# A three-stage decoder block: values weighed per batch in 32-row column tiles, softmax after the turn, first FFN layer amid attention

### Which function is being tuned?

```python
x = _layernorm(x + recurrence(x))          # conv of 4 taps, two gates, a scan over time, times gelu(x @ w_y)
# attention: q from x, k and v from ctx (77 tokens, 96 channels), 16 heads of 8
attn = jnp.einsum('bhqd,bhkd->bhqk', q, k) * scale
attn = jnp.clip(attn, -CLAMP, CLAMP)
attn = jax.nn.softmax(attn, axis=-1)
o = jnp.einsum('bhqk,bhkd->bqhd', attn, v).reshape(B, Nq, Cq)
x = _layernorm(x + o @ Wo + bo)
W1 = einsum('k,kir,kro->io', softmax(fc1_logits), fc1_A, fc1_B)    # 128 x 512
W2 = einsum('k,kir,kro->io', softmax(fc2_logits), fc2_A, fc2_B)    # 512 x 128
x = _layernorm(x + gelu(x @ W1) @ W2)
```

### What does the change do?

- Scores are computed negated (keys are scaled by -SCALE), in five matmuls into three banks: six heads, six heads, four heads. Maximum, subtraction and limit become minimum, subtraction and a maximum with zero, in two parts (12 heads, 4 heads), and three buffers take the shifted scores. The limit at zero goes from DVE and ACT to ACT (872 columns) and POOL (the other 360).
- PE turns the shifted scores, not the probabilities: 12 transposes a turn (four heads' 308 rows in three pieces), four to a bank of a ring of three banks. ACT takes the exponential on the way out of PSUM, in three pieces of 512 columns, so the copies fall away.
- The values are weighed once a batch (twice for the last): 12 matmuls, 512 columns wide, each with 32 columns of weights that go to a column tile of 32 PSUM rows: three heads of eight channels and their sums in one bank, the fourth head in another.
- Turning back, dividing, projecting and the second layer norm go by batch (half a batch at the end). W2 is composed in 16 matmuls of 512 columns with b2 as weights, and then turned, all of it ahead of the weighing.
- The first FFN layer of batch 0 is placed in turn 12, and the second one of batch 0 as far as its first half at turn 14.
- Square roots are taken as exp(0.5 ln x), which leaves one table set for exp and ln; three of the four first layer norms' root steps go from POOL to ACT and DVE, the gating product from POOL to DVE.

The lists of all five engines are written out in a new order; of them only parts are shown.

```diff
+GC = D // NG
+GT = 3
+KTL = NG * GT
+CH = 4
+NC = KTL // CH
+NZ = 3
+CAPS = 2 * QUAD + 2 * P
+ZW = (NG - 1) * QUAD + 3 * M + P
+UNITS = ((0, 0, TPB), (1, 0, TPB), (2, 0, TPB), (3, 0, TPB // 2), (3, TPB // 2, TPB // 2))
+LATER = {10: [("ln2", 0)], 12: _hidden(0), 14: [("ln2", 1)],
+         15: [*_hidden(1), ("ln2", 2), *_hidden(2), ("ln2", 3), *_hidden(3), ("ln2", 4), *_hidden(4)]}
...
-        vhat = sb("vhat", [P, B, 2, RT, HH, VC])
+        vhat = sb("vhat", [P, B * NG, GT, GC])
...
+        MB, DB = bank[6], bank[7]
+        def ring(use):
+            return bank[3 + RING[use] % 3]
+        def pair(u):
+            return (MB, DB) if u < NUN - 1 else (bank[0], bank[1])
...
+        S_PARTS = (((0, 0, 4, 0, 0), (1, 0, 2, 0, 4), (1, 2, 2, 1, 0), (2, 0, 4, 1, 2)), ((3, 0, 4, 2, 0),))
...
             for b in range(1, B):
                 sp.wait_ge(s_qh, b)
                 sp.wait_ge(s_ql, b)
                 if b >= 2:
-                    sp.wait_ge(s_sps, TPB * (b - 1))
+                    sp.wait_ge(s_sps, 2 * TPB * (b - 1))
...
+            def compose_w2(k):
...
+                last = mm(MB, b2s[:, k], a2[:, k], start=(k == 0), stop=(k == KT - 1))
...
+            def scores(t, part):
...
+                if t >= 1:
+                    pe.wait_ge(s_z, 2 * (t - 1) + part + 1)
+                for g, head, n, k, at in S_PARTS[part]:
+                    last = mm(bank[k][:, at * M:(at + n) * M], qs[:, b % 2, g, (t % TPB) * P:(t % TPB + 1) * P],
+                              ks[:, b, g, head * M:(head + n) * M], start=True, stop=True)
+                last.then_inc(s_sps, 1)
...
+            def turn_scores(t, c):
+                pe.wait_ge(s_c1 if c == 2 else s_c0, t + 1)
...
+                o = wait_ring(("piece", NC * t + c))
+                for n in range(CH):
+                    g, j = divmod(CH * c + n, GT)
+                    lo = g * QUAD + (j * P if j < 2 else 3 * M)
+                    last = nc.tensor.transpose(o[:, n * P:(n + 1) * P], z[:, t % NZ, lo:lo + P], idn[:])
+                last.then_inc(s_ptps, 1)
-                for i in range(RT):
-                    last = mm(AT[:, f * P:(f + 1) * P], vhat[:, t // TPB, f, i].rearrange("p h c -> p (h c)"),
-                              ptb[:, f, i * P:(i + 1) * P], start=(i == 0), stop=(i == RT - 1))
-                last.then_inc(s_ot, 1)
+            def weigh_values(u, j):
+                b, first, n = UNITS[u]
+                if j == 0:
+                    pe.wait_ge(s_pt, NC * (TPB * b + first + n))
...
                 for g in range(NG):
+                    last = mm(pair(u)[j == 2][g * GC:(g + 1) * GC, 0:n * P], vhat[:, NG * b + g, j],
+                              pT[b % 2][:, GT * g + j, first * P:(first + n) * P], start=(j != 1), stop=(j != 0))
...
+            turn_scores(7, 0)
+            turn_scores(7, 1)
+            turn_scores(7, 2)
+            project(0)
+            scores(9, 0)
+            scores(9, 1)
+            weigh_values(1, 0)
+            weigh_values(1, 1)
+            weigh_values(1, 2)
+            turn_scores(8, 0)
+            turn_scores(8, 1)
+            turn_scores(8, 2)
+            turn_out(1)
+            scores(10, 0)
...
             def cap(t):
-                act.wait_ge(s_z, t + 1)
-                z = zb[t % 2][:, HALF:2 * HALF]
-                fn(z, z, ACT.Relu, scale=-1.0).then_inc(s_zn, 1)
+                act.wait_ge(s_z, 2 * t + 2)
+                zz = z[:, t % NZ, 0:CAPS]
+                fn(zz, zz, ACT.Relu).then_inc(s_c0, 1)
...
+            def probs(t, c):
+                n = NC * t + c
+                b = t // TPB
                 act.wait_ge(s_ptps, n + 1)
...
+                fn(pT[b % 2][:, CH * c:CH * (c + 1), at:at + P],
+                   ring(("piece", n)).rearrange("p (i t) -> p i t", t=P), ACT.Exp, scale=-1.0).then_inc(s_pt, 1)
...
+            def shift_scores(t, part):
...
+                v.scalar_tensor_tensor(
+                    z[:, t % NZ, lo:lo + k * n * M].rearrange("p (k h m) -> p k h m", k=k, m=M), score_part(part), CLAMP,
+                    heads(mc, part).unsqueeze(3).to_broadcast([P, k, n, M]), ALU.min, ALU.subtract).then_inc(s_z, 1)
-            def cap_scores(t):
...
-                v.tensor_scalar(zb[t % 2][:, 0:HALF], zb[t % 2][:, 0:HALF], 0.0, None, ALU.min).then_inc(s_zc, 1)
...
+            def cap(t):
+                pool.wait_ge(s_z, 2 * t + 2)
+                zz = z[:, t % NZ, CAPS:H * M]
+                g.tensor_scalar(zz, zz, 0.0, None, ALU.max).then_inc(s_c1, 1)
```

More of the change, by code:

```diff
@@ L287, in _ @@
             sp.wait_ge(s_vt, 1)
[L288 to L291, removed]
+            for i, row, key, n in VR_CUTS:
+                sp.dma_start(vr[row:row + n, i], vt[key:key + n]).then_inc(s_vr, 16)
             for b in range(1, B):
@@ L384, in compose_w2, with compose_w1 @@
[L384 to L400, removed]
+            def compose_w1(k):
+                if k == 0:
+                    pe.wait_ge(s_a1w, 1)
+                    pe.wait_ge(s_kl, 1)
+                if k % (KT // 2) == 0:
+                    pe.wait_ge(ld["b1a" if k == 0 else "b1b"], 16)
+                last = mm(MB, a1[:, k], b1s[:, k], start=(k == 0), stop=(k == KT - 1))
+                if k == KT - 1:
+                    last.then_inc(s_w1ps, 1)
@@ new lines, in turn_out, with turn_attention @@
+            def turn_out(u):
+                n = UNITS[u][2]
+                pe.wait_ge(s_ots, u + 1)
+                for k in range(2):
+                    for i in range(n):
+                        last = nc.tensor.transpose(pair(u)[k][:, i * P:(i + 1) * P], oab[:, k, i * P:(i + 1) * P], idn[:])
+                last.then_inc(s_opt, 1)
+            def turn_attention(u):
+                pe.wait_ge(s_on, u + 1)
+                for i in range(UNITS[u][2]):
+                    last = nc.tensor.transpose(pair(u)[0][:, i * P:(i + 1) * P], on[:, i * P:(i + 1) * P], idn[:])
+                last.then_inc(s_onps, 1)
@@ new lines, in project, with turn_ln2 @@
+            def project(u):
+                pe.wait_ge(s_ont, u + 1)
+                for i in range(UNITS[u][2]):
+                    last = mm(pair(u)[1][:, i * P:(i + 1) * P], onT[:, i * P:(i + 1) * P], w[:, W_O], start=True, stop=True)
+                last.then_inc(s_rps, 1)
+            def turn_ln2(u):
+                b, first, n = UNITS[u]
+                pe.wait_ge(s_x2n, u + 1)
+                o = wait_ring(("ln2", u))
+                for i in range(n):
+                    last = nc.tensor.transpose(o[:, i * P:(i + 1) * P], x2n[:, b * TPB + first + i], idn[:])
+                last.then_inc(s_x2tps, 1)
@@ new lines, in _ @@
+            gate_x(0)
+            branch_y(3)
+            gate_a(0)
+            gate_a(1)
+            gate_x(1)
+            values()
+            gate_x(2)
+            gate_x(3)
+            gate_a(2)
+            gate_a(3)
+            compose_w1(0)
+            compose_w1(1)
+            compose_w1(2)
+            compose_w1(3)
+            compose_w1(4)
+            compose_w1(5)
+            compose_w1(6)
+            compose_w1(7)
+            compose_w1(8)
+            compose_w1(9)
@@ new lines, in _ @@
+            turn_r1(0)
+            compose_w1(10)
+            compose_w1(11)
+            compose_w1(12)
+            compose_w1(13)
+            compose_w1(14)
+            compose_w1(15)
+            turn_r1(1)
+            turn_ln1(0)
+            turn_r1(2)
+            compose_w2(0)
+            stack_q0(0)
+            stack_q0(1)
+            stack_q0(2)
+            stack_q0(3)
+            compose_w2(1)
+            compose_w2(2)
+            compose_w2(3)
+            scores(0, 0)
+            scores(0, 1)
@@ new lines, in _ @@
+            compose_w2(4)
+            turn_ln1(1)
+            turn_r1(3)
+            compose_w2(5)
+            compose_w2(6)
+            scores(1, 0)
+            project_q(1)
+            compose_w2(7)
+            compose_w2(8)
+            scores(1, 1)
+            compose_w2(9)
+            turn_ln1(2)
+            turn_scores(0, 0)
+            compose_w2(10)
+            scores(2, 0)
+            scores(2, 1)
+            turn_scores(0, 1)
+            turn_scores(0, 2)
+            project_q(2)
@@ new lines, in _ @@
+            turn_scores(1, 0)
+            compose_w2(11)
+            turn_scores(1, 1)
+            scores(3, 0)
+            scores(3, 1)
+            turn_scores(1, 2)
+            turn_ln1(3)
+            compose_w2(12)
+            turn_scores(2, 0)
+            turn_scores(2, 1)
+            project_q(3)
+            turn_scores(2, 2)
+            scores(4, 0)
+            scores(4, 1)
+            compose_w2(13)
+            turn_scores(3, 0)
+            turn_scores(3, 1)
+            turn_scores(3, 2)
@@ new lines, in _ @@
+            compose_w2(14)
+            compose_w2(15)
+            scores(5, 0)
+            scores(5, 1)
+            turn_w2()
+            turn_scores(4, 0)
```

(309 more changed lines are left out.)

1131 lines of the change are left out of this document (603 added, 528 removed).

### What does the profiler show before the change?

One profiled execution on the slowest core, in us unless ns is written; L12 is line 12 of the kernel. 1 busy time (PEld: TensorE's weight loads), 2 busy tenths in 40 slices (PEclk: granted clock), 3 DMA queues, 4 the chain that ended last, 5 costly groups with the idle time before them and its releaser, 6 DMA issues.

```text
span 179.1 us, 3294 instructions
## 1 busy us (share of the span) xinstructions
PE 163.3 (91%) x1088; PEld 129.8 (72%) x1088; DVE 131.4 (73%) x287; ACT 121.8 (68%) x236; POOL 75.2 (42%) x141
## 2 busy tenths in 40 slices
PE   0999949999986999999999999999999999999970
PEld 0345315445757889799999999999999863866870
DVE  0589997989549869999999999999982230327393
ACT  2689999910581889778888888888888477152200
POOL 0006389548993799932222222222222240213051
PEclk9999996999999999999999999999999999999998
DMA  4999999910341034343003420000000000010123
GB/s 99 239 326 436 401 448 417 428 68 5 106 134 53 2 92 103 86 103 87 5 13 69 101 60 4 0 0 4 0 4 0 0 2 4 0 31 29 33 59 88
DMA packets 8001, 18.53 MB, mean 103 GB/s; under 512 B 1857, under 2 KB 4289, under 8 KB 7216
## 3 DMA queue, kind: packets, MB, share of 16 engines
q1 hardware_dynamic: 7984, 18.32, 31.0%
HBM read 12.81 MB, written 1.05 MB: 77 GB/s over the span
## 4 chain that ended last, share of the span: by engine, by line
PE 60%; DVE 20%; ACT 7%; POOL 5%; issue 3%; DMA 2%; SPq 1%; POOLq 0%; DVEq 0%
PE ps L483 18%; PE ps L470 8%; DVE x L850 7%; PE ps L380 7%; PE ps L456 6%; PE ps L587 6%; PE ps L605 5%; PE ps L397 3%; POOL rs L1111 2%; PE ps L516 2%; DMA lg<-in_logits 2%; DVE kst L870 2%; ACT x1p L692 2%; DVE mx L921 2%; ACT qs L703 1%
## 5 line engine op out<-in xcount | busy, mean ns | idle before, releaser
L483 PE MATMUL ps<-b1s,vhat 128*72 128x128 f32 x320 | 40.2, 273 | 0.0
L483 PEld LDWEIGHTS ps<-b1s,vhat 128*72 128x72 f32 x320 | 35.4, 143 | 0.0
L1110 POOL TENSOR_SCALAR ve<-mv 128x1 f32<-128x1 f32 (+1 forms) x20 | 4.2, 210 | 52.4 <-DVE mv L974 48.5
L921 DVE TENSOR_REDUCE mx<-ps 128x16 f32<-128x1232 f32 x16 | 23.0, 1438 | 1.5 <-PE ps L456 0.4
L730 ACT COPY b1s<-ps 128x640 f32<-128x640 f32 x32 | 22.0, 688 | 1.5 <-PE ps L470 1.3
L470 PE MATMUL ps<-idn,b1s 128*128 128x128 f32 x160 | 22.8, 273 | 0.1
L470 PEld LDWEIGHTS ps<-idn,b1s 128*128 128x128 f32 x160 | 17.5, 141 | 0.6 <-issue 0.5
L397 PEld LDWEIGHTS ps<-b2s,a 128*128 128x128 f32 x128 | 15.9, 192 | 2.4 <-issue 2.4
L456 PE MATMUL ps<-ks,qs 128*128 128x308 f32 (+2 forms) x96 | 15.4, 296 | 1.9 <-issue 1.9
L397 PE MATMUL ps<-b2s,a 128*128 128x128 f32 x128 | 16.9, 275 | 0.0
L794 ACT ACTIVATE b1s<-ps 128x512 f32<-128x512 f32 x16 | 9.3, 600 | 10.4 <-PE ps L587 10.4
(11 more groups left out here) (116 smaller groups left out, 333.5 us busy)
## 6 DMA issues: line engine op xcount, KB each, us to landing
b1s<-in_b SPq DMA_DIRECT2D x2, 2048.0 KB, 16.4
a<-in_a2T SPq DMA_DIRECT2D x2, 2048.0 KB, 25.9
qs<-gx SPq DMA_DIRECT2D x24, 64.0 KB, 2.0
qs<-uu SPq DMA_DIRECT2D x24, 64.0 KB, 2.0
xc<-in_xT SPq DMA_DIRECT2D x4, 256.0 KB, 5.5
a<-in_a1T SPq DMA_DIRECT2D x1, 1024.0 KB, 9.8
b2s<-in_b SPq DMA_DIRECT2D x1, 1024.0 KB, 15.5
out<-a SPq DMA_DIRECT2D x8, 128.0 KB, 1.8
```

The source lines that it names most:

```text
L483: last = mm(AT[:, f * P:(f + 1) * P], vhat[:, t // TPB, f, i].rearrange("p h c -> p (h c)"), ptb[:, f, i * P:(i + 1) * P], start=(i == 0), ...
L921: v.tensor_reduce(mx[:], SC.rearrange("p (h m) -> p h m", m=M), AX_X, ALU.max).then_inc(s_top, 1)
```

### What were the times without the change?

| | |
|---|---|
| time, median of 3 runs | 181.08 us (180.76 to 182.51) |
| the profiled execution, its own time | 180.93 us |
| its span | 179.1 us |
| PE busy | 163.3 us (91% of the span) |
| DVE busy | 131.4 us (73%) |
| ACT busy | 121.8 us (68%) |
| POOL busy | 75.2 us (42%) |
| the chain that ended last, by engine | PE 60%, DVE 20%, ACT 7%, POOL 5% |
| mean granted PE clock | 0.986 of full speed |

### What was predicted before the run?

PE was taken to bound the kernel at 4.57 us a turn, DVE hardly slacker and the bound afterwards. Savings of 7, 10, 5 and 2 us make 24 us, less 0 to 10 us: 157 us predicted, range 147 to 170.

### Faster or slower?

Change in run time: +1.2%.

After the change the kernel takes 183.19 us (median of 7 runs, 181.96 to 183.9), against 180.79 us (180.28 to 182.51) for the kernel before on the same chip: a ratio of 1.0115, 95% interval 1.007 to 1.016. It is 1.2% slower where 157 us was forecast. The profiled execution took 181.96 us, its span is 180.2 us. Executions of one kernel differ by up to 4% here, so the range stands beside each median; a ratio leaves out the executions marked slow, and is given only where more than one is left.

What follows compares the result with a forecast made beforehand.

Steps and rivals of the forecast that it cites:

- The turns start about 6 us earlier and run during that work, which saves another 10 us: Front: turns start about 6 us earlier and run while PE composes W2 (some 20 us today), saving another 10 us.
- 7 us for shorter turns: Attention: 16 turns, at 4.1 us each instead of 4.57 us, save about 7 us.
- Column tiles take 1.4 us a turn: Weighing on PE: 1.4 us a turn, between 2.6 us strictly one after another and 0.65 us fully overlapped.
- the forecast's rival, tiles that don't overlap: Weighing: no overlap, PE needs 5.2 us a turn, kernel ends at 185 us with waits; chance of slower 0.06.
- 4.1 us a turn, bound by DVE: Attention turn: DVE 3.3 us plus 0.8 us and some waiting for score banks, 4.1 us; PE about 4.0, ACT under 4.
- The tail falls by 5 us for the FFN and 2 for W2: After attention: one batch's FFN share and layer norms, 5 us, and W2's last quarter, 2 us, move amid attention.
- Query copies may cost some of it: Query copies, which must land before turn 4, and new latencies in the fixed order may cost 0 to 10 us.

### Why was the prediction wrong?

**The main cause.** The attention began 11.2 us later (first extrema of the scores at 67.47 us instead of 56.25), because the rewritten lists delay the front, and this took back the 10.1 us that the turns and the tail gained. With only two stretches of the lists put back in the order of before (PE's x branches ahead of its y branches, DVE's key split ahead of the gating products and the copy of the values) the kernel took 176.55 us, 0.9725 times the kernel before (0.9682 to 0.9769), where the changed kernel stands at 1.0115; in its trace start, last shift and end all moved by 5.9 us. That explains why nothing was gained, but not the whole distance to 157 us. With the front mended as far as its first extrema came at 56.82 us, the kernel still took 175.01 us, ratio 0.965 (0.9594 to 0.9706): that is about 8 of the 26 us between forecast and measurement. (That run has both of these orders, the query stacks ahead of the transposing of the third batch's residual, and the residual additions first on POOL.)

**"The turns start about 6 us earlier and run during that work, which saves another 10 us": the step that failed.** (That work is PE's composing of W2.) It was an assumption, without a row that follows the new lists through the front. Together with 7 us for shorter turns it was to bring the last shift of the scores 17 us forward; the last shift ended 7.9 us later. Even with the mended front it ended at 134.3 us, against 132.5 before the change: the first two turns beside W2's composing took 5.7 and 6.0 us, not 4.1. Up to the split of the keys, 6.9 us were lost in three shares: 1.9 us because the x branches come later, 3.2 us because the convolution gets a second step of 3.99 us, and 1.8 us for the gating products (now DVE's) and the copy in front of or between the key splits.

The second share is a meeting of two engines: a convolution step of DVE reads two SBUF operands and usually takes 0.76 us; started behind POOL's pass over the weights b2 (22.04 us, 3.86 us long) it ended 0.55 us after that pass, at 26.45 us. Before, the convolution was done 1 us ahead of the pass. With POOL's pass held back until the convolution and the first products were done, and nothing else changed, the convolution fell from 15.7 to 12.4 us and the time was 180.99 us (177.87 to 182.03), against 181.79 for the kernel before. The Trainium skill, "SBUF — State Buffer", section "Who interferes with whom", says that a DVE instruction with two SBUF inputs contends with a GpSimd instruction that reads SBUF, and that the port pair the two share is an exclusive lock; the trace agrees, with 3.99 us instead of 0.76, and so does the key split, which reads PSUM and one SBUF operand and takes 3.04 us beside POOL's pass as without it. The first share shows when the collision is out of the way: with POOL's pass held back the convolution ended at 25.0 us with the y branches first and at 22.8 us with the x branches first.

The further 4.3 us between keys and scores come from PE's list, which puts the transposing of the third residual ahead of the query stacks, and from its clock, granted at a mean of 0.77 from 56 to 70 us after PE had waited. With the stacks put ahead of it the way from the keys to the first extrema fell from 33.9 to 30.6 us, and the ratio was 0.9938 (0.9891 to 0.9985).

**No share alone was seen to carry it.** With the x branches first alone the kernel took 181.92 us (177.27 to 183.09), with the keys first alone 181.96 us, ratio 1.0 (0.995 to 1.005), with POOL's pass held back alone 180.99 us; with both orders 176.55. Each of them alone leaves others of the delays in place. With the x branches first the collision was still there in the traced execution, while the same lists up to that point missed it in the run with both orders. What the x branches first are worth without the collision was not measured; one execution of ten took 177.27 us. With both orders and POOL's pass held back behind the first half of the key split, four executions took 176.43 to 178.43 us.

**"Column tiles take 1.4 us a turn": right in kind, and too careful.** Twelve matmuls of a batch take 2.71 us, 0.7 us a turn; one after another they would take 10.3 us, at 0.86 each. So four tiles run nearly at once, and the forecast's rival, tiles that don't overlap, is refuted; that its 185 us lies near the measured time is chance. The reason given for 1.4 us, that the two passes of a matmul follow each other, did not cost what was allowed for it. The Trainium skill, "TensorEngine Tiling (Array Packing)", section "Key Properties", says that different tiles can execute matmuls in parallel; the trace agrees, with these 2.71 us.

**"4.1 us a turn, bound by DVE": the period is right where nothing else is in the way, the bound in part.** From turn 5 to turn 9 (counted from 0) the turns are 4.1 to 4.3 us apart. In the first three of them DVE is idle for 0.75 to 1.05 us ahead of the extrema, waiting for the scores, which PE starts only when DVE's shift has left the banks; so a ring of both engines sets the pace there. In the two turns behind them DVE does not wait for scores. But the first five intervals take 4.7 us on average, since PE composes W2 between them in passes of 0.43 us; the one in which batch 1 is weighed takes 5.6, and the last two 6.5 and 5.4. So 16 turns take 73.0 us, not 66, and gained 3.3 us where 7 were forecast for the turns alone. The last turns: from 125.4 to 137.1 us the chain of waits runs through PE alone, with 2.9 us for batch 2's weighing and 3.6 us for the first FFN layer. With that layer taken out the intervals were 5.4 and 5.2 us, and the chain ran through the copy and the division of the weighed batch on ACT and DVE instead. What would shorten them wasn't tried.

**"The tail falls by 5 us for the FFN and 2 for W2": right in the sum.** What follows the last shift fell from 46.6 to 39.8 us. With the FFN of batch 0 put back behind the last turn the kernel took 187.34 us, ratio 1.0311 (1.0252 to 1.037): that part of the change alone is worth 3.6 us. W2's share wasn't measured alone.

**"Query copies may cost some of it": right, but only once the start is mended.** With POOL's pass held back alone, turn 4 waits for them, and of the 3.8 us that the start gained only 1.2 us reach the last shift: 1.2 us go at turn 4, and 1.6 us between turns 11 and 13, where the granted clock was 0.74 (120 to 124 us) and that of the changed kernel 1.00. With the whole front mended the last 5 us of an earlier start bring less than 1% (ratio 0.965 after 0.9725, the intervals overlap). The first turn stretches from 4.1 to 5.7 us, and 2.8 us are lost between turns 11 and 13, with the clock at a mean of 0.72 from 108 to 120 us. Every trace with such a fall of the clock at these turns lost 0.7 to 2.8 us there; with the x branches first alone and with both orders alone, the clock stayed at 1.00 there and the lead stayed whole. Why the clock falls in some of these kernels and not in others stays open.

### What carries over to other kernels?

A gain in the middle of a kernel counts from where that middle begins: follow the new order of every engine's list through the front, to the first instruction of the stage that was made faster, before adding up the gain. A long POOL pass over SBUF can be put where DVE reads PSUM, as here beside the key split, which took 3.04 us with it or without. A start that moves by a microsecond can run into such a pass, and then the delay is that of what is left of it, 3.2 us here. When a stage is brought forward, look at which transfers it must not overtake, and whether the clock holds.

### What was not expected of the hardware?

- Four column tiles of 32 columns together worked nearly four times as fast as full matmuls one after another: 24 passes of 512 columns in 2.71 us, 0.11 us each, where the FFN's passes of the same width take 0.43.
- DVE and POOL met in an all-or-nothing way: a step of 0.76 us took 3.99 us behind a POOL pass of 3.86 us and ended 0.55 us after it, while DVE's key split took 3.04 us with or without POOL beside it.
- POOL's limit at zero took 1.11 us for 360 columns, longer than ACT's 0.93 us for 872.
